# Two graph-attention layers: normalising the second layer's attention in its own PSUM bank, and a new order of VectorE's work

**Trace summary.** How to read it: one execution, slowest core, us unless ns; L and a number is a source line. 1 busy time by engine, 2 the same in 40 slices (tenths; PEclk the granted TensorE clock), 3 DMA queues, 4 the chain that set the end, 5 groups by cost and what they waited for, 6 DMA issues and landing times.

```text
span 1007.5 us, 38534 instructions
## 1 busy us (share of the span) xinstructions
PE 943.3 (94%) x13696; PEld 620.2 (62%) x13696; DVE 856.2 (85%) x4428; ACT 871.3 (86%) x1865; POOL 893.4 (89%) x920
## 2 busy tenths in 40 slices
PE   5899999999999999998889999999999999999865
PEld 2456666666666666665556666666666666666532
DVE  5589999999989999987788988998989998888762
ACT  4599999999999999988888888888888888888761
POOL 3679999999999999989999999999999999999981
PEclk9899999999999999999999999999999999999977
DMA  9159999999999999998799999999999999998985
GB/s 305 39 103 180 190 191 196 200 191 185 196 189 189 186 202 188 185 182 163 152 180 181 184 174 193 184 186 178 179 187 191 185 177 180 167 163 156 160 176 115
DMA packets 510594, 179.00 MB, mean 178 GB/s; under 512 B 458306, under 2 KB 510404, under 8 KB 510404
## 3 DMA queue, kind: packets, MB, share of 16 engines
q1 hardware_dynamic: 510404, 176.56, 92.6%
HBM read 38.08 MB, written 25.17 MB: 63 GB/s over the span
## 4 chain that ended last, share of the span: by engine, by line
PE 38%; ACT 22%; POOL 14%; issue 13%; DVE 6%; DMA 6%; SPq 1%; DVEq 0%; POOLq 0%; ACTq 0%
PE ps_v L920 17%; PE ps_qk L920 11%; ACT scores L557 9%; DMA probsT<-probs 5%; PE ps_o L998 5%; ACT scores L564 5%; ACT probs L578 4%; POOL probs L411 4%; POOL probs L417 4%; POOL scores L398 3%; DVE vals L684 3%; PE ps_s L982 3%; ACT hT L521 2%; PE ps_turn L911 2%; POOL y L423 1%
## 5 line engine op out<-in xcount | busy, mean ns | idle before, releaser
L723 DVE CUSTOM_DVE_ANT_0 scores<-ps_s,bias 128x128 f32<-128x128 f32 x1536 | 342.1, 285 | 1.2 <-issue 0.8
L920 PE MATMUL ps_qk<-hT,w 128*128 128x512 f16 x1152 | 271.2, 381 | 0.0
L557 ACT ACTIVATE scores<-scores,log_top 128x128 f32<-128x128 f32 x768 | 237.3, 392 | 1.4 <-POOL log_top L405 0.2
L417 POOL TENSOR_TENSOR probs<-scores,probs 128x768 f16<-128x768 f32 x128 | 210.6, 1645 | 8.7 <-ACT probs L572 3.5
L411 POOL TENSOR_TENSOR probs<-scores,probs 128x768 f16<-128x768 f32 x128 | 211.1, 1650 | 5.5
L920 PE MATMUL ps_v<-w,hT 128*128 128x384 f16 x1152 | 211.1, 329 | 0.0
L398 POOL TENSOR_TENSOR scores<-scores,top 128x768 f32<-128x768 f32 x128 | 188.2, 1470 | 10.3 <-DVE top L723 10.0
L920 PEld LDWEIGHTS ps_qk<-hT,w 128*128 128x128 f16 x1152 | 113.3, 98 | 123.9 <-issue 2.8
L920 PE MATMUL ps_v<-hT,w 128*128 128x256 f16 x1116 | 142.9, 273 | 17.1 <-DVE vals L684 12.0
L920 PEld LDWEIGHTS ps_v<-w,hT 128*128 128x128 f16 x1152 | 113.5, 99 | 65.7 <-issue 2.7
L998 PE MATMUL ps_o<-vals,probsT 128*128 128x33 f16 x4608 | 137.5, 178 | 14.4 <-DMA probsT<-probs 13.0
(11 more groups left out here) (74 smaller groups left out, 1347.5 us busy)
## 6 DMA issues: line engine op xcount, KB each, us to landing
xin<-in_x_dram SPq DMA_DIRECT2D x64, 192.0 KB, 3.3
x<-y SPq DMA_DIRECT2D x64, 192.0 KB, 3.5
xin<-x SPq DMA_DIRECT2D x64, 192.0 KB, 3.1
out_dram<-y SPq DMA_DIRECT2D x64, 192.0 KB, 3.6
adj_in<-in_adj_dram SPq DMA_DIRECT2D x32, 256.0 KB, 3.8
probsT<-probs SPq DMA_TRANSPOSE x256
scores<-in_L_gnn_Wv_dram SPq DMA_DIRECT2D x2, 576.0 KB, 6.4
scores<-in_L_gnn_Wq_dram SPq DMA_DIRECT2D x2, 576.0 KB, 6.4
```

The source lines that it names most:

```text
L417: nc.gpsimd.tensor_tensor(probs[:, k % 2, 1, SHIFTED:HEADS], scores[:, k % RING, SHIFTED:HEADS], probs[:, k % 2, 0, SHIFTED:HEADS], ALU.su ...
L557: ins = nc.scalar.activation(t, t, ACT.Exp, bias=log_top[:, k % RING, j:j + 1])
L723: ins = nc.vector.tensor_tensor_reduce(scores[:, k % RING, h, :], ps_s[:, j, P * u:P * (u + 1)], bias[:, k // BG % 2, k % BG, :], SCALES[l ...
L920: ins = nc.tensor.matmul(dst, stationary(a, t), moving(b, t), start=(row is None and t == 0 and n == 0), stop=(t == KT - 1 and n == 2))
```

**Timings so far.**

| what | value |
|---|---|
| time, median of three runs | 1007.21 us |
| the profiled execution: its time, and the span of its profile | 1009.2 us, 1007.5 us |
| busy in the span: TensorE, VectorE, ScalarE, GpSimd | 943.3, 856.2, 871.3, 893.4 us |
| busy from 700 to 900 us: TensorE, VectorE, ScalarE, GpSimd | 197.38, 179.24, 175.70, 185.85 us |
| granted TensorE clock from 700 to 900 us | 1.00 |
| one normalisation (L773), ScalarE's high half of attention (L587), its low half (L784) | 0.57, 0.47, 0.56 us |

**Task.**

```python
h = jnp.maximum(_layernorm(x, axis=-1), 0.0)
x = x + L0(h, adj)     # q, k, v = h @ W + b; softmax(q k / sqrt(32) + beta * adj, where adj > 0) @ v
h = jnp.maximum(_layernorm(x, axis=-1), 0.0)
# L1:
q = (h @ Wq.T).reshape(b, n, 12, 32)
k = (h @ Wk.T).reshape(b, n, 12, 32)
v = (h @ Wv.T + bv).reshape(b, n, 12, 32)
scores = einsum('bqhd,bkhd->bhqk', q, k) * 384**-0.5 + (adj + adj)[:, None]
scores = where(any(scores != 0, axis=-1), scores, -inf)
out = einsum('bhqk,bkhd->bqhd', nan_to_num(softmax(scores)), v).reshape(b, n, h)
x = x + out @ Wo.T + bo
```

**Change tried.** The normalised attention of the second layer is written back over the attention product in `ps_o` (only passes whose normalising comes after the last projection still use `ps_turn`). The next attention product therefore waits for attention's low half, and the transposing of rows no longer does. In the second layer, and in the steps after it, VectorE adds the value bias before the guard and the normalisation, takes hT's low half (`rows_low`) after them, and takes attention's low half before query/key's low half. ScalarE takes attention's high half ahead of the high halves of query/key and values.

```diff
--- before.py
+++ after.py
@@ -108,7 +108,6 @@
         ps_o = bank("ps_o")
         ps_turn = bank("ps_turn")
         zero_top = ps_o[:, HEADS * VW + 4:HEADS * VW + 4 + HEADS]
-        attn = ps_turn[:, 0:D]
         hidden = ps_s[:, 0:2, UNITS * P:(UNITS + 1) * P]
 
         s_w = [sem(f"s_w{n}") for n in range(RING)]
@@ -192,6 +191,12 @@
         def qk_bank(t, j):
 
             return ps_qk if j == 0 else ps_o if t < BG else ps_v
+
+        def attn_of(k):
+
+            if k + LATE >= PASSES:
+                return heads(ps_turn[:, 0:D])
+            return heads(ps_o[:, 0:HEADS * VW])[:, :, 0:HD]
 
         def turned(k):
 
@@ -584,7 +589,7 @@
                 if layer_of(k - 2) == 1:
 
                     act.wait_ge(s_attnT[k % 2], DMA * ((k - GRAPHS) // 2))
-                nc.scalar.activation(attn16[:, k % 2, 0, :], attn, ACT.Copy).then_inc(s_attn_hi, 1)
+                nc.scalar.activation(heads(attn16[:, k % 2, 0, :]), attn_of(k), ACT.Copy).then_inc(s_attn_hi, 1)
 
             act.wait_ge(s_consts, 4)
             nc.scalar.activation(one_exp[:, :], log_scale[:, :], ACT.Exp).then_inc(s_one_exp, 1)
@@ -628,11 +633,11 @@
                     if exps:
                         exp_first(t - EXP)
                 else:
+                    if late == 1:
+                        attn_high(t - LATE)
                     if layer_of(t) == 1:
                         qk_high(t, 0)
                         values_high(t)
-                    if late == 1:
-                        attn_high(t - LATE)
                     if layer_of(t) == 1:
                         qk_high(t, 1)
                     if exps:
@@ -770,7 +775,7 @@
                     if layer_of(k - 1) == 1:
 
                         dve.wait_ge(s_attn_lo, k - GRAPHS)
-                    nc.vector.tensor_tensor(heads(attn), sums, r, ALU.mult).then_inc(s_attn, 1)
+                    nc.vector.tensor_tensor(attn_of(k), sums, r, ALU.mult).then_inc(s_attn, 1)
                 else:
                     dve.wait_ge(s_recip, k + 1)
                     if k >= RING:
@@ -781,7 +786,7 @@
             def attn_low(k):
 
                 dve.wait_ge(s_attn_hi, k - GRAPHS + 1)
-                nc.vector.tensor_tensor(attn16[:, k % 2, 1, :], attn, attn16[:, k % 2, 0, :],
+                nc.vector.tensor_tensor(heads(attn16[:, k % 2, 1, :]), attn_of(k), heads(attn16[:, k % 2, 0, :]),
                                         ALU.subtract).then_inc(s_attn_lo, 1)
 
             def finish(k):
@@ -874,18 +879,18 @@
                 else:
                     if late is not None:
                         reciprocals(t - LATE)
-                    if layer_of(t + SPLIT) is not None:
-                        rows_low(t + SPLIT)
+                    if layer_of(t) == 1:
+                        values_low(t)
                     if late == 1:
                         guard(t - LATE)
                     if late is not None:
                         normalise(t - LATE)
-                    if layer_of(t) == 1:
-                        values_low(t)
+                    if layer_of(t + SPLIT) is not None:
+                        rows_low(t + SPLIT)
+                    if late == 1:
+                        attn_low(t - LATE)
                     if layer_of(t) == 1:
                         qk_low(t, 0)
-                    if late == 1:
-                        attn_low(t - LATE)
                     if layer_of(t + STAT) is not None:
                         statistics(t + STAT)
                     if layer_of(t) == 1:
@@ -992,7 +997,7 @@
                 if layer_of(k - 1) == 0:
                     pe.wait_ge(s_y, k)
                 elif layer_of(k - 1) == 1:
-                    pe.wait_ge(s_attn, k - GRAPHS)
+                    pe.wait_ge(s_attn if k - 1 + LATE >= PASSES else s_attn_lo, k - GRAPHS)
                 for h in range(HEADS):
                     for m, (a, b) in enumerate(((0, 0), (0, 1), (1, 0))):
                         ins = nc.tensor.matmul(ps_o[:, VW * h:VW * (h + 1)], probsT[:, k % 2, a, h, :],
@@ -1008,9 +1013,6 @@
                 elif k > 2 * BG:
 
                     pe.wait_ge(s_hT_lo, k)
-                if layer_of(k - TURN - LATE) == 1:
-
-                    pe.wait_ge(s_attn_lo, k - TURN - LATE + 1 - GRAPHS)
                 turn(h_rows[:, k % 2, :], turned(k)).then_inc(s_hT, 1)
 
             def project_out(k):
```

**Effect.** Run time went down by 0.8%.

The changed kernel takes 1000.73 us (median of ten runs, 996.5 to 1003.52), the kernel before 1008.44 us beside it (ten runs, 1006.39 to 1011.81). The ratio is 0.992 with a 95% interval of 0.9902 to 0.9939, so the kernel is faster by about 7.7 us. The profiled executions have spans of 998.6 us and, before, 1007.5 us. Lines in this profile stand five lower than in the kernel before (L684 is now L689, L920 is L925).

The account below looks back on a forecast made before the run. TensorE was taken to bound the second layer, at about 7.98 us a pass. Giving back 0.17 us in each of 56 to 60 steps, 9.5 to 10 us, led to 997.5 us, range 994.5 to 1002.5 us.

Parts of the forecast that it names:

- TensorE sets the pace of the second layer, and waits only for the value bias: Second layer: TensorE busy 197.38 of 200 us; the second projection's weight load waits for the value bias, 11.1 us in all.
- The idle time of 0.27 us at the weight load is worth only 0.17 us: Second projection: starts 0.78 us after the scores, 0.61 us when unhindered as in the first layer, so 0.17 us a step.
- The value bias would end over 1.5 us sooner: VectorE's second-layer step: with the value bias put first, it ends over 1.5 us sooner, near 768.9 us.
- The new wait of the attention product for attention's low half has 0.6 us to spare: Next attention product: attention's low half done at 770.7 us, product wants to start at 771.33 us, so the wait is free.
- the way to a slower kernel: Attention's low half slips behind a late ScalarE copy, 0.25 us too late; about 0.1 us a step lost, 1013 us; slower 0.06.
- 56 to 60 steps give back 0.17 us each, 9.5 to 10 us: Second-layer steps: each of 56 to 60 gives back 0.17 us, 9.5 to 10 us in all.
- GpSimd only in the steps from 700 to 900 us: Second layer: GpSimd, busy 185.85 of 200 us, would fit a step of 7.8 us too.
- The drain kept its time: Drain at the kernel's end: it keeps its time, as does the first layer.

**Why the prediction was right, and where a term was off.**

The kernel is faster, by 7.7 us (ratio 0.992, 0.9902 to 0.9939); 997.5 us with a range of 994.5 to 1002.5 us was forecast, and 1000.73 us came. The forecast was a gain of 9.7 us, counted from the 1007.21 us of three runs; ten runs of the kernel before gave 1008.44 us. Of the 3.2 us between forecast and result this base is 1.2 us, and 2.0 us is gain that did not come.

The main cause of the outcome is the order of VectorE's work in the second layer. Before, the addition of the value bias stood behind hT's low half, which waited 0.47 us in each step for ScalarE, and behind the guard and the normalisation; TensorE's second projection needs the bank that this addition empties, and started 0.78 us after the scores instead of 0.61. With the addition moved ahead alone, and the attention left in its old bank, a step took 7.81 us instead of 7.98, as with the whole change, and the kernel 1005.16 us beside 1009.81. That is a gain of 4.7 us and not 7.7: in its trace one step of 12.08 us, with TensorE idle 2.66 us for a transfer of transposed probabilities, accounts for 4.3 us. Whether such a stall belongs to that order or to chance is open.

The steps of the argument, one by one:

- **TensorE sets the pace of the second layer, and waits only for the value bias.** Right for the steps in which all stages are in the second layer. With that wait gone it is busy 199.93 of 200 us between 700 and 900 us at full granted clock (197.38 before), and the other engines wait for it.
- **The idle time of 0.27 us at the weight load is worth only 0.17 us**, since a product in the first layer follows the scores 0.61 us after their start. Right to a hundredth: 0.61 us and 7.81 us a step.
- **The value bias would end over 1.5 us sooner.** Right: 1.04 us before the scores' start instead of 0.73 us after it, 1.8 us in all. That is far more than was needed. hT's low half with its wait took 0.95 us ahead of the addition, the guard and the normalisation 0.73 us, and taking away either was enough. With the bias behind the normalisation again, and hT's low half still behind both, the bias ended 0.69 us before the projection, steps also took 7.81 us and the kernel 1001.65 us. With hT's low half first, then the bias, then the rest, it ended 0.76 us before the projection; that kernel lost its gain at another place, told next.
- **The new wait of the attention product for attention's low half has 0.6 us to spare.** Right: 0.69 us. From 600 to 950 us TensorE never waited for it, and only once at the border of the layers, 0.78 us. It is a real wait all the same. With hT's low half put back in front of the value bias that room was used up, attention's low half ended 0.22 us after the weight load could have started, a step took 8.03 us and the kernel 1011.59 us. With the bank changed alone and both engines in their old orders, a step took 8.43 us and the kernel 1034.88 us. The prediction had named this as the way to a slower kernel, with the low half 0.25 us late and 1013 us. That ending is a true one, only not of the order that the change has.
- **56 to 60 steps give back 0.17 us each, 9.5 to 10 us.** This is the term that was mis-sized. The traces have 50 such steps, and they gave 7.83 us; two of them took 0.25 us longer each. The first ten steps of the second layer raise the lead of the changed kernel (how much earlier it reaches the same pass) by 0.35 us in all. GpSimd is busy 7.75 of 8 us there and, as far as the traces show, sets a pace of its own; the value bias ended up waiting for it (10.1 us in seven waits). The prediction looked at GpSimd only in the steps from 700 to 900 us, where it has room. The last four steps with projections have no low half of hT, and took 7.48 us in both kernels. The drain kept its time, as forecast: the lead was 8.94 us ahead of it and 8.9 us at the end. The 8.9 us hold also 0.75 us of lead at the entry to the second layer, before the change does anything; that part is luck of the two executions.

The Trainium skill, in "PSUM — Partial Sum Buffer", section "Engine vs sequencer instructions", says that the queues of ScalarE, VectorE and GpSimd are strictly first in, first out. By that rule the trace of the kernel before agrees: TensorE ended the values at 767.95 us, the reciprocal started at 768.03 us, and yet VectorE sat idle 0.47 us in front of hT's low half, with the addition three instructions further on in its queue.

Between the medians of the timed runs (7.7 us) and the difference of the two profiled executions (8.9 us) lies one microsecond; the interval of the ratio, taken of 1008.44 us, is 6.2 to 9.9 us and holds both.

**What to carry to other kernels.**

When an engine works through a fixed list in each step, look for an instruction in it that waits for another engine, and at all that stands between it and a result that a third engine needs: here the lateness cost 0.17 us in each of 50 steps, and moving one line repaired it. Size such a repair by the distance between starts in a stretch that has no wait (0.61 us), not by the idle time shown (0.27 us), and count only the steps in which nothing else is full. A buffer used in place saves a bank but ties its last reader to its next writer; give it only where the last reader can be moved early enough, for here the same change of bank cost 0.45 us a step in the old order and nothing in the new one. It gained nothing in a step either: 7.81 us was reached without it.

**What the runs showed of the hardware that was not expected.**

TensorE's granted clock fell for a short time at the border of the layers. The changed kernel from 500 to 512 us, in stretches of 4 us (busy us and instructions of PE, PEld, DVE, ACT, POOL, then granted clock, DMA share, GB/s):

```profile
500.00:504.00 4.00, 2.85 (x47) 1.36 (x45) 1.44 (x14) 3.84 (x10) 3.84 (x6) 1.00 0.22 44
504.00:508.00 4.00, 2.49 (x47) 2.16 (x48) 3.75 (x10) 3.06 (x6) 4.00 (x4) 0.89 1.12 210
508.00:512.00 4.00, 4.00 (x18) 2.04 (x17) 3.63 (x29) 3.66 (x9) 3.75 (x5) 0.68 1.06 194
```

A mean of 0.68 is a mixture of the two levels, 2.4 and 1.2 GHz. TensorE had stood idle 1.88 us for the value bias and 0.78 us for attention's low half just before, and the value projection then took 2.73 us instead of 1.63. The kernel before kept 1.00 at this place; the runs with the value bias behind the normalisation, with hT's low half in front, and with the bank alone fell to 0.77, 0.65 and 0.60 in the same 4 us, from 508 us on. The two idles do not tell the kernels apart: the run with the value bias moved alone had 1.90 and 0.74 us of idle at the same place and kept 1.00. It fell elsewhere, to 0.58 from 676 to 680 us, behind its stall of 2.66 us. What decides is open. The product that follows starts 2.57 us after the value projection (508.31 to 510.88) instead of 1.46, so the dip makes the value projection about 1.1 us longer. That it cost the kernel anything is not shown: without the dip, the run with the value bias moved alone was 0.90 us ahead of the kernel before at pass 66, behind this stretch, and the changed kernel with it 1.10 us.

A further thing seen in every kernel is that the weight load of the scores has 0.42 us of idle time in front, which the profile puts down to "issue". "TensorE: Matmul & The Clock Gate" of the Trainium skill, section "Step-by-step: what each phase is for", says that a weight load is drawn ahead of products under way where their row groups do not conflict or it goes to the background buffer. In the changed kernel the load of the scores (32 rows) starts at 763.90 us, 0.07 us before the product ahead of it, over 128 rows, ends at 763.97; the load of the query/key product (128 rows) starts at 761.71 us, 0.33 us before the product ahead of it ends at 762.04. So the wider load is drawn ahead and the narrow one hardly is; no run here tells why.
